# Linear attention and a quantised FFN on eight cores: loads, engine orders and filling products rearranged

## The edit

The loads of the rows of the residual (`xr`) and of gamma, beta and the biases (`ffn_rows`) are issued ahead of w3's, whose issue still waits for the last reader of c. `ffn_bias` and `ffn_matmul` take the half as an argument, so that the calls of a half stand one by one in TensorE's list. The lists of all four computing engines are reordered. The filling products stay 24 at the start and 3 in the head, and are placed otherwise; in the tail they stay 60, of which 13 instead of 12 now stand behind the last product that is needed.

```diff
 # SyncE
             sp.dma_start(fw_raw[0][:, :, :], w1).then_inc(w_in[0], 16)
+            sp.dma_start(xr[0][:, :], xg[0]).then_inc(xr_in[0], 16)
+            sp.dma_start(xr[1][:, :], xg[1]).then_inc(xr_in[1], 16)
+            sp.dma_start(ffn_rows[:, :, :], rowsB).then_inc(ffn_in, 16)
             sp.wait_ge(c_lo0_v, 1)
...
             sp.dma_start(fw_raw[1][:, :, :], w3).then_inc(w_in[1], 16)
-            sp.dma_start(xr[0][:, :], xg[0]).then_inc(xr_in[0], 16)
-            sp.dma_start(xr[1][:, :], xg[1]).then_inc(xr_in[1], 16)
-            sp.dma_start(ffn_rows[:, :, :], rowsB).then_inc(ffn_in, 16)
 # GpSimd, the start
-            memset("ones_c0", cA[0][C:KK, :].bitcast(F32), 1.0)
-            memset("ident", ident[:, :], 0.0)
-            memset("M0", Mblk[0][:, :, :], 0.0)
-            memset("nmk0", nmk[:, :, :, :], 0.0)
             memset("nmq0", nmq[:, :, :, :], 0.0)
+            memset("nmk0", nmk[:, :, :, :], 0.0)
+            memset("M1", Mblk[1][:, :, :], 0.0)
+            memset("ident", ident[:, :], 0.0)
             affine("ident1", ident, ALU.not_equal, 1.0, 0, [-1, P], 1)
...
 # ScalarE, the head
             wk_hi()
             wq_hi()
             c_again(1)
+            prep_c(1)
             k_row(0)
             prep_q(0)
             exp(0, 0)
+            q_again(0)
             exp(0, 1)
-            prep_c(1)
-            prep_c(2)
-            a_copy(0)
             exp(0, 2)
             prep_c(3)
-            q_again(0)
+            c_again(3)
+            a_copy(0)
             exp(0, 3)
+            prep_c(2)
+            q_rows(0)
             a_copy(1)
-            q_rows(0)
+            prep_q(1)
             kv_copy(0)
...
 # ScalarE, the tail
             weight_copy(0, 1)
+            gelu_table()
             weight_copy(1, 0)
-            diagonal(0, 0)
             first_round(0)
             square(2)
+            diagonal(0, 0)
             transposed(0, 0, 0)
+            square_last()
             transposed(0, 0, 1)
-            square_last()
             weight_copy(1, 1)
-            gelu_table()
             first_gelu()
             variance(1)
+            first_round(1)
+            diagonal(0, 1)
             scales_copy(1)
-            first_round(1)
+            transposed(0, 1, 0)
+            inverses_copy(1)
             diagonal(1, 0)
-            inverses_copy(1)
             transposed(1, 0, 0)
...
 # VectorE, the head
             c_lo0()
-            wk_lo0()
             input_stats(0)
             maximum(0, 0)
+            input_moments(0)
             maximum(0, 1)
-            input_moments(0)
+            rsqrt("p0", "w")
             maximum(0, 2)
             maximum(0, 3)
-            rsqrt("p0", "w", "seed", "s", "q1", "q2", "r", "y")
+            rsqrt("p0", "seed")
+            wk_lo0()
+            rsqrt("p0", "s", "q1", "q2", "r", "y")
             input_shift("p0")
...
 # VectorE, the end
-            ffn(1, "s2", "inv2", "round2_0", "round2_1")
+            ffn(1, "s2", "inv2", "round2_0", "round2_1", "tr_1")
             ffn(0, "f")
-            ffn(1, "tr_1", "f_0", "f_1")
+            ffn(1, "f_0", "f_1")
 # TensorE, the start (WARM_MATMULS 11 -> 10)
             guard(0, 0)
             guard(0, 1)
-            keep_warm("start", 2)
+            keep_warm("start", 3)
             guard(0, 2)
-            keep_warm("start", 2)
+            keep_warm("start", 1)
             guard(0, 3)
             keep_warm("start", 5)
             k_row(0)
-            keep_warm("start", 4)
+            keep_warm("start", 5)
             logits(0, 0)
...
 # TensorE, the tail
-            keep_warm("tail", 3)
+            keep_warm("tail", 6)
             ffn_transpose(0, 0, 0)
-            keep_warm("tail", 3)
-            ffn_bias(0, 0)
-            keep_warm("tail", 3)
-            ffn_matmul(0, 0)
-            keep_warm("tail", 6)
+            keep_warm("tail", 1)
+            ffn_bias(0, 0, 0)
+            keep_warm("tail", 4)
+            ffn_matmul(0, 0, 0)
+            keep_warm("tail", 4)
             residual_transpose(1)
             keep_warm("tail", 10)
             weight_scales(1)
-            keep_warm("tail", 9)
+            keep_warm("tail", 10)
+            ffn_transpose(0, 1, 0)
             weight_inverses(1)
-            keep_warm("tail", 1)
-            ffn_transpose(0, 1, 0)
             keep_warm("tail", 6)
             ffn_transpose(1, 0, 0)
             ffn_transpose(1, 0, 1)
-            ffn_bias(1, 0)
+            ffn_bias(1, 0, 0)
+            ffn_bias(1, 0, 1)
+            ffn_matmul(1, 0, 0)
+            ffn_matmul(1, 0, 1)
+            keep_warm("tail", 2)
+            ffn_bias(0, 1, 0)
+            keep_warm("tail", 3)
+            ffn_matmul(0, 1, 0)
             keep_warm("tail", 1)
-            ffn_matmul(1, 0)
-            ffn_bias(0, 1)
-            keep_warm("tail", 3)
-            ffn_matmul(0, 1)
-            keep_warm("tail", 2)
             ffn_transpose(1, 1, 0)
             ffn_transpose(1, 1, 1)
-            ffn_bias(1, 1)
-            keep_warm("tail", 1)
-            ffn_matmul(1, 1)
-            keep_warm("tail", 12)
+            ffn_bias(1, 1, 0)
+            ffn_bias(1, 1, 1)
+            ffn_matmul(1, 1, 0)
+            ffn_matmul(1, 1, 1)
+            keep_warm("tail", 13)
```

More of the change, by code:

```diff
@@ L39 @@
 QUADS = ((-0.9034881562067097, 1.7068055372623325), (-4.242018097566164, 5.265407097559076))
-WARM_MATMULS = 11
+WARM_MATMULS = 10
 POOL_STEPS = [
[6 rows of a table removed]
[6 rows of a table added]
 ]
 CONST_V = [
-    "warm", "magic", "neg_magic", "identb", "wk_lo0", "q_sel", "g8", "ident16",
+    "warm", "magic", "neg_magic", "identb", "wk_lo0", "q_sel", "ident16", "g8",
 ]
@@ L360, in residual_scaled @@
                 pool.tensor_tensor(x1b[g][:, :], x1b[g][:, :], rsw[1], ALU.mult).then_inc(pool_done, 1)
+            memset("nmq0", nmq[:, :, :, :], 0.0)
+            memset("nmk0", nmk[:, :, :, :], 0.0)
+            memset("M1", Mblk[1][:, :, :], 0.0)
+            memset("ident", ident[:, :], 0.0)
+            affine("ident1", ident, ALU.not_equal, 1.0, 0, [-1, P], 1)
+            memset("hsel", hsel[:, :], 1.0)
+            wk_lo1()
+            memset("A1", Aext[C:KK, :, C:C + 1], 1.0)
             memset("ones_c0", cA[0][C:KK, :].bitcast(F32), 1.0)
-            memset("ident", ident[:, :], 0.0)
+            memset("A0", Aext[0:C, :, C:C + 1], 0.0)
@@ L364, in _ @@
+            affine("hsel1", hsel, ALU.is_ge, 0.0, C * GUARD, [1, HID], -C)
+            affine("hsel2", hsel, ALU.is_ge, 0.0, C - 1 - C * GUARD, [-1, HID], C)
             memset("M0", Mblk[0][:, :, :], 0.0)
-            memset("nmk0", nmk[:, :, :, :], 0.0)
-            memset("nmq0", nmq[:, :, :, :], 0.0)
-            affine("ident1", ident, ALU.not_equal, 1.0, 0, [-1, P], 1)
+            memset("ones_c2", cA[2][C:KK, :].bitcast(F32), 1.0)
+            memset("M0b", Mblk[0][C:P, :, P + 1:MW], 1.0)
@@ L368, in _ @@
             memset("ones_c3", cA[3][C:KK, :].bitcast(F32), 1.0)
[L369 to L377, removed]
@@ L378, in _ @@
             memset("M0a", Mblk[0][0:C, :, P:P + 1], 1.0)
             memset("M1a", Mblk[1][0:C, :, P:P + 1], 1.0)
-            affine("hsel2", hsel, ALU.is_ge, 0.0, C - 1 - C * GUARD, [-1, HID], C)
+            memset("M1b", Mblk[1][C:P, :, P + 1:MW], 1.0)
+            memset("A2", Aext[C:KK, 1:H, 0:C], 0.0)
+            wq_lo()
             c_lo(1)
-            memset("M0b", Mblk[0][C:P, :, P + 1:MW], 1.0)
-            memset("A2", Aext[C:KK, 1:H, 0:C], 0.0)
+            q_n(1)
+            q_lo(1)
@@ L384, in _ @@
             c_lo(2)
-            q_n(1)
-            memset("M1b", Mblk[1][C:P, :, P + 1:MW], 1.0)
-            q_lo(1)
+            memset("ones_c1", cA[1][C:KK, :].bitcast(F32), 1.0)
+            c_lo(3)
             q_n(2)
-            c_lo(3)
             q_lo(2)
@@ L394, in _ @@
             halve(0, 0, 3)
+            q_n(3)
             weight_rows(0, 1)
-            q_n(3)
             weight_rows(0, 2)
+            q_lo(3)
             weight_rows(0, 3)
@@ L401, in _ @@
             halve(0, 1, 3)
-            q_lo(3)
             halve(1, 0, 1)
@@ L405, in _ @@
             halve(1, 0, 3)
-            first_bias_scaled()
             halve(1, 1, 1)
@@ L409, in _ @@
             halve(1, 1, 3)
+            first_bias_scaled()
             weight_rows(1, 0)
-            weight_rows(1, 1)
             halve(2, 0, 1)
             residual_bias(0)
+            halve(2, 0, 2)
+            weight_rows(1, 1)
             weight_rows(1, 2)
-            halve(2, 0, 2)
+            halve(2, 0, 3)
             weight_rows(1, 3)
-            halve(2, 0, 3)
             halve(2, 1, 1)
@@ L562, in _ @@
             exp(0, 0)
+            q_again(0)
             exp(0, 1)
-            prep_c(1)
-            prep_c(2)
-            a_copy(0)
             exp(0, 2)
             prep_c(3)
-            q_again(0)
+            c_again(3)
+            a_copy(0)
             exp(0, 3)
+            prep_c(2)
```

(268 more changed lines are left out.)

## The computation

```python
def block(x, ctx):                       # x, ctx: (32, 64, 512)
    q = Wq @ layernorm(x)                # 8 heads of 64; Wk, Wv act on ctx
    k, v = Wk @ ctx, Wv @ ctx
    q = softmax(q, over the 64 channels of a head) * 64 ** -0.5
    k = softmax(k, over the 512 positions)
    o = Wo @ ((k v^T)^T q) + bo          # per head, then the output product
    x = x + o / norm(o, over 64 channels) * g * sqrt(64)
    h = layernorm(x) * gamma + beta      # over the 512 positions
    h = fq(h) @ fq(w1)^T + b1            # fq: int8 fake-quantisation by rows
    h = gelu(h)
    return x + fq(h) @ fq(w3)^T + b3
```

## Where the time went without the edit

| | before |
|---|---|
| median of 3 runs | 96.2 us (96.19 to 96.21) |
| profiled execution, its own time | 96.2 us |
| span of its slowest core | 94.5 us (cores 94.3 to 94.5) |
| granted TensorE clock, every core | 1.00 |
| TensorE matmul busy | 90.9 us, 96% |
| VectorE busy | 75.1 us, 79% |
| ScalarE busy | 57.3 us, 61% |
| GpSimd busy | 53.0 us, 56% |

### One profiled run, no edit

One profiled execution on the slowest core, in us unless ns is written; L12 is line 12 of the kernel. 1 busy time (PEld: TensorE's weight loads), 2 busy tenths in 40 slices (PEclk: granted clock), 3 DMA queues, 4 the chain that ended last, 5 costly groups with the idle time before them and its releaser, 6 DMA issues.

```text
span 94.5 us, 1735 instructions; the slowest of 8 cores (94.3 to 94.5 us)
## 1 busy us (share of the span) xinstructions
PE 90.9 (96%) x559; PEld 59.6 (63%) x563; DVE 75.1 (79%) x221; ACT 57.3 (61%) x122; POOL 53.0 (56%) x72
## 2 busy tenths in 40 slices
PE   4976999999999999999999999999899999999998
PEld 1322574466854878877678777758897355665562
DVE  1099999989999689996965988789979889935940
ACT  5514399588746965955467785463769965476300
POOL 6899838426000898899675736789788100059100
DMA  0699996000000049993000000000000000000023
GB/s 21 189 170 276 204 327 260 0 0 7 3 0 0 0 121 358 297 243 104 0 0 0 0 7 0 0 0 0 0 0 3 0 7 0 0 0 0 0 111 111
DMA packets 2810, 6.66 MB, mean 71 GB/s; under 512 B 498, under 2 KB 1138, under 8 KB 2418
## 3 DMA queue, kind: packets, MB, share of 16 engines
q1 hardware_dynamic: 2802, 6.56, 24.6%
HBM read 6.04 MB, written 0.52 MB: 69 GB/s over the span
## 4 chain that ended last, share of the span: by engine, by line
PE 89%; POOL 4%; DVE 3%; ACT 1%; issue 1%; POOLq 0%
PE G L1129 15%; PE U L1159 14%; PE U L1266 14%; PE A L1074 8%; PE B L1112 4%; PE B L1115 4%; PE B L1113 4%; PE B L1116 4%; PE G L1141 3%; PE G L1266 3%; PE A L1254 2%; PE A L1238 2%; PE A L1159 2%; PE B L1254 2%; PE B L1238 2%; PE X L1173 1%
## 5 line engine op out<-in xcount | busy, mean ns | idle before, releaser
L1129 PE MATMUL G<-Ek,cT 128*65 128x512 f32 x32 | 16.3, 592 | 0.0
L1159 PEld LDWEIGHTS U<-Mblk,Eq 128*128 128x128 f32 x112 | 14.2, 190 | 2.6 <-issue 1.7
L1159 PE MATMUL U<-Mblk,Eq 128*128 128x130 f32 x112 | 15.2, 278 | 0.3 <-ACT Eq L486 0.3
L1266 PE MATMUL U<-warm 128*128 128x512 bf16 x59 | 15.2, 379 | 0.1
L486 ACT ACTIVATE Ek<-B 128x512 f32<-128x512 f32 x16 | 9.2, 592 | 6.9 <-PE B L1113 6.7
L750 DVE TENSOR_REDUCE nmk<-A 128x1 bf16<-128x512 f32 x16 | 10.8, 678 | 0.7 <-PE A L1074 0.5
L752 DVE TENSOR_REDUCE nmq<-A 128x8 bf16<-128x512 f32 x16 | 10.7, 681 | 0.3 <-PE A L1074 0.2
L486 ACT ACTIVATE Eq<-B 128x512 f32<-128x512 f32 x16 | 9.0, 590 | 3.0 <-PE B L1116 2.7
L1266 PEld LDWEIGHTS U<-warm 128*128 128x128 bf16 x63 | 6.0, 98 | 6.6 <-issue 1.7
L784 DVE TENSOR_TENSOR V<-U,rs 128x512 f32<-128x512 f32 x14 | 9.6, 686 | 0.3
L1074 PE MATMUL A<-cS,wkS 128*128 128x512 f32 x16 | 8.4, 545 | 1.4 <-DVE nmk L750 0.7
(11 more groups left out here) (175 smaller groups left out, 200.3 us busy)
## 6 DMA issues: line engine op xcount, KB each, us to landing
fw_raw<-w SPq DMA_DIRECT2D x1, 1024.0 KB, 7.1
c_rows<-w SPq DMA_DIRECT2D x1, 1024.0 KB, 5.5
ffn_rows<-rowsB SPq DMA_DIRECT2D x1, 1024.0 KB, 9.7
c_rows<-c SPq DMA_DIRECT2D x4, 128.0 KB, 5.4
x_rows<-x SPq DMA_DIRECT2D x4, 128.0 KB, 5.3
xr<-xg SPq DMA_DIRECT2D x2, 256.0 KB, 6.0
cT<-ctxT SPq DMA_DIRECT2D x1, 390.0 KB, 6.2
wk_raw<-wk SPq DMA_DIRECT2D x1, 256.0 KB, 3.0
```

Of the source, the lines that this page charges most:

```text
L1129: last = pe.matmul(G[0:KK, :], cT[:, b, j, :], Ek[b % 2][:, j, :], start=j == 0, stop=j == NJ - 1)
L1159: last = pe.matmul(bank[:, q * UW:q * UW + MW], Eq[b][:, q, j * P:(j + 1) * P], Mblk[b % 2][:, q, :], start=True, stop=True)
L1266: pe.matmul(bank[:, 0:512], warm[:, 0:P], warm[:, :], start=True, stop=True)
```

## A guess before measuring

The prediction took the kernel as a chain of waits between engines at both ends and through TensorE almost without a gap from about 12 to 66 us; 0.55 + 0.22 = 0.77 us saved gave 95.4 us, range 94.7 to 96.3.

## Timing with the edit

Run time went up by 0.71%.

The changed kernel takes 96.87 us (median of 14 runs, 96.35 to 99.07); the kernel before, on the same chips, 96.22 us (14 runs, 96.12 to 96.90). The ratio is 1.0071, with a 95% interval of 1.0050 to 1.0091: slower by 0.7%, where 0.8% less was forecast. The ratios in this document leave out executions in which one half of the chip ran longer at a lower granted clock and those over 1.5% above the fastest of the same kernel; the medians and ranges hold all.

What follows compares the result with a forecast made beforehand.

Steps and rivals of the forecast that it cites:

- The start's gain of 0.55 us: Head: with ones_c0 no longer ahead of GpSimd's identity, the first logits start 0.5 to 0.6 us earlier, taken as 0.55.
- What the start saves is carried to the end: Middle, about 12 to 66 us: TensorE's chain has almost no gap, so the 0.55 us passes whole unless new waits open.
- The way to a slower kernel that the prediction named: Reordered middle: two new TensorE waits for maxima or exponentials, 0.69 us each, giving 96.8 us; chance of slower 0.16.
- The tail's 0.22 us: Tail: one filler goes from ahead of the last products to behind them, so these and the store come 0.22 us earlier.
- The moved loads bring nothing: Loads of the rows and w3: issuing them earlier ends no wait on the chain, so it gains nothing.

## Afterwards

### Why the prediction was wrong

**The main cause.** The change moves VectorE's cast of the identity to f16 from 33.1 us to 19.2 us, into the head, where GpSimd has just begun a subtraction; there it takes 1.34 us instead of 0.22, ahead of the maxima that the next sequence's first step needs, and TensorE waits 0.73 us for them. With that one call moved up by a few places the kernel took 95.70 us instead of 96.87, and went from a ratio of 1.0071 to one of 0.9941 to the kernel before. On a core whose start was the same in both kernels the last output step came 0.85 us earlier. The prediction did not price this move at all: it is one line in a long reordered list. The cast explains why a core with early loads is no faster than before (its last output step starts at 91.01 us, 91.16 us before). That the time rose by 0.65 us is the lag of the slowest core, told at the end of this part.

**The start's gain of 0.55 us: there, but only on some cores.** The argument was that VectorE waits 3.66 us for GpSimd's identity, so that one memset fewer ahead of it starts everything earlier. The first row of key maxima came 0.72 us earlier on cores with early loads, 0.19 us on the worst of the profiled eight. With the memset moved alone in the kernel before it came 0.58 us earlier at best, and the time did not change (ratio 0.9996, 0.9976 to 1.0015).

**"What the start saves is carried to the end": the step that failed.** The prediction read the middle as a chain through TensorE without a gap, let the start's gain through it whole unless the new orders open waits, and put such waits at nothing. One opened. Between 13 and 23 us the two engines were about equally full before (VectorE busy for 9.36 of the 10 us, TensorE for all 10), so 1.1 us more on VectorE became the one new wait of TensorE, 0.73 us for the maxima. Without the cast the gain is not carried whole either: with the memset moved alone in the kernel before, 0.58 us at the first row of key maxima were 0.30 us at the next sequence's row and 0.31 us at the last output step. The way to a slower kernel that the prediction named, two new waits of 0.69 us and 96.8 us, comes near the measured time by luck: there is one such wait, it came from a stretched cast and not from an order in which TensorE asks too early, and the rest of the time is the slowest core's lag.

**The tail's 0.22 us: the filler is right, the total is luck.** One filler of 0.22 us went from ahead of the last products, and the counts of fillers worked as the prediction had them. From the last exponentials to the last output step core 1 needed 0.19 us less (25.22 for 25.41 us), but two terms that the prediction did not have nearly cancel in that: 0.19 us lost to a later start of the products behind the last exponentials, which now wait for VectorE's division, and 0.14 us won at the last transposes.

**The moved loads bring nothing: borne out.** With them put back the kernel took 96.68 us against 96.87 us, and with the cast moved as well 95.86 us against 95.70 us: no gain of one sign, and the cores scatter as before.

**What the prediction left out: the time is that of the slowest of eight cores.** Before, VectorE's late start hid when the loads of x and the output weights landed: no core waited for them, and the cores started within 0.02 us of each other. In the changed kernel the three slowest traced cores wait 0.3 to 0.6 us for one of them, and the starts differ by 0.5 us. With the cast moved the fastest cores ended at 93.2 us in some executions, 1.2 us under the 94.4 us of the kernel before, but the time gained only 0.5 us. What made single cores of the changed kernel take 95 to 97 us in some executions stays open, as none of those was traced. With the cast moved up and the loads put back one core of 95.2 us was: it waited 1.1 us for a load of c and 0.7 us for the output weights, and no other core did. Starting VectorE 0.57 us later again, with the cast moved up, did not end the scatter: the kernel took 99.95 us. On five of the sixteen cores traced with that start GpSimd's subtraction on the key weights, released by their landing, came 0.02 to 0.03 us ahead of VectorE's first subtraction, which then took 1.1 us longer, and these cores took 96.8 to 98.2 us. On three of the five TensorE's granted clock fell too.

### What to carry to other kernels

Before a short copy or cast is moved in VectorE's list, look in the trace at what GpSimd does at that moment in the new place: the same instruction cost 0.22 us or 1.34 us here, by which of the two engines came first by 0.03 us. A start that waits for another engine by a fixed time also hides the scatter of the loads; when that wait is taken away, judge by the slowest of the cores and over many executions, not by one undisturbed core. And a chain through one full engine does not show that a second engine has room: read both engines' busy time in the stretch before work is added to either.

### What the runs showed of the hardware

- Operations of VectorE with two inputs in SBUF wait for a running GpSimd subtraction as well, small ones too: in the traces with the cast moved up and the memset put back ahead of the identity, 0.69 became 1.78 us on 64x512 elements, and 0.15 became 1.24 us on 64x1. The Trainium skill, "SBUF — State Buffer", section "Who interferes with whom", says that an instruction of VectorE with two inputs in SBUF contends with a GpSimd instruction that reads SBUF. These traces agree: 1.78 us on the five cores where GpSimd came first, 0.68 or 0.69 us on the eleven others.
- GpSimd is stretched too: in the same traces its subtraction on the key weights took 1.48 us where it began while VectorE's subtraction was running, and 1.25 us where it was first.
- Whole cores of one execution differ with it: 93.8 us beside 98.2 us from the same program, with the order of two instructions decided by 0.02 us on the slower core.
- On that slower core TensorE's granted clock, a mean over stretches of 2 us, fell to 0.73 and then 0.50 of full speed, 1.2 of its 2.4 GHz, behind a stretch in which TensorE was busy for 0.35 of 2 us; in the stretch from 20 to 22 us it was at 0.92 again.
